# Local attention weights zeroed behind the exponential instead of masked ahead of it, with a finer PSUM plan and a shorter routing chain

## What was changed

The mask products ahead of the local scores are dropped. The exponential then runs on all scores, and the weights outside the window are zeroed in place: of the first half of a unit by VectorE, as a minimum with a tile that holds 0 or 3e38, of the second half by GpSimd, with two selects and a memset. The maxima keep their mask products. PSUM is planned by banks: units take turns on two slots of two banks, side jobs on two single banks, so projections, norms and back transposes are cut in halves. In the opening, parts are stored as each projection is ready, the first units wait for q and k2 but not for k, the maxima of batch 0 come later, and 64 products whose result is not used run ahead of the first unit. In the routing some steps are merged or dropped, one product goes to GpSimd, and 32 comparisons become two wide ones.

```diff
-    jobs = [("feat", 0, 0, 0), ("kweight", 0, 0, 0), ("turn", 0, 0, 0), ("k2weight", 0, 0, 0), ("qk", 0, 0, 0),
-            ("turn", 1, 0, 0), ("k2", 0, 0, 0), ("qk", 1, 0, 0), ("k2", 1, 0, 0), ("v", 0, 0, 0)]
+    opening = [("feat", 0, 0, 0), ("kweight", 0, 0, 0), ("turn", 0, 0, 0), ("k2weight", 0, 0, 0), ("proj", 0, 0, 0),
+               ("proj", 0, 1, 0), ("turn", 1, 0, 0), ("proj", 0, 2, 0), ("proj", 1, 0, 0), ("proj", 1, 1, 0),
+               ("proj", 1, 2, 0), ("v", 0, 0, 0)]
+    jobs = [(*job, k % 6) for k, job in enumerate(opening)]
+    side = [4]
+
+    def extra(kind, b, n):
+        jobs.append((kind, b, n, 0, side[0]))
+        side[0] = 9 - side[0]
+
     for b in range(B):
-        before, after, ahead = b > 0, b + 1 < B, b + 2 < B
+        behind, after, ahead = b > 0, b + 1 < B, b + 2 < B
         for n in range(UNITS):
-            jobs += [("unit", b, n, 0), ("unit", b, n, 1)]
-            if b == 0 and n < 4:
-                jobs += [("max", 0, 2 * n, 0), ("max", 0, 2 * n + 1, 0)]
-            if n == (0 if before else 4):
-                jobs.append(("negmax", b, 0, 0))
-            if n == 0 and ahead:
-                jobs.append(("turn", b + 2, 0, 0))
-            if n in (1, 3) and before:
-                jobs.append(("norm", b - 1, n // 2, 0))
-            if n == 2 and ahead:
-                jobs.append(("qk", b + 2, 0, 0))
-            if n == 4 and ahead:
-                jobs.append(("k2", b + 2, 0, 0))
-            if n == 5 and before:
-                jobs.append(("back", b - 1, 0, 0))
-            if n == 6 and after:
-                jobs.append(("v", b + 1, 0, 0))
-            if n == 7 and before:
-                jobs.append(("out", b - 1, 0, 0))
+            jobs += [("unit", b, n, 0, 0), ("unit", b, n, 1, 2)]
+            late = 0 if behind else 1
+            if n == 0 and behind:
+                extra("negmax", b, 0)
+            if n == late and ahead:
+                extra("turn", b + 2, 0)
+            if n in (1, 3) and behind:
+                for half in range(2):
+                    extra("norm", b - 1, n - 1 + half)
+            if n == 2 + late and ahead:
+                extra("proj", b + 2, 0)
+                extra("proj", b + 2, 1)
+            if n == 4 + late:
+                if ahead:
+                    extra("proj", b + 2, 2)
+                if after:
+                    extra("v", b + 1, 0)
+            if n == 5 and behind:
+                extra("back", b - 1, 0)
+                extra("back", b - 1, 1)
+            if n == 7 and behind:
+                extra("out", b - 1, 0)
+            if b == 0 and 2 <= n < 8:
+                jobs += [("max", 0, m, 0, 4) for m in ((n - 2,) if n < 6 else (2 * n - 8, 2 * n - 7))]
+            if b == 0 and n == 8:
+                extra("negmax", 0, 0)
             if n >= 8 and after:
-                jobs.append(("max", b + 1, n - 8, 0))
-    jobs += [("norm", B - 1, 0, 0), ("norm", B - 1, 1, 0), ("back", B - 1, 0, 0), ("out", B - 1, 0, 0)]
-    return [(*job, k % SLOTSC) for k, job in enumerate(jobs)]
+                jobs.append(("max", b + 1, n - 8, 0, 4))
+    for kind, count in (("norm", 4), ("back", 2), ("out", 1)):
+        for n in range(count):
+            extra(kind, B - 1, n)
+    return jobs
...
+    AWAKE = 64
...
-        sc = ctx.enter_context(nc.psum_tensor("scores", [P, SLOTSC, 1024], F32))
+        sc = ctx.enter_context(nc.psum_tensor("scores", [P, 6, T], F32))
...
+        limit = sb("limit", [P, NW, WIN])
...
+            store_all(0)
+            sp.wait_ge(stored[0], SPLIT)
+            load_k2(0)
+            load_q(0)
+            sp.wait_ge(k2_loaded[0], LOADED)
+            sp.wait_ge(q_loaded[0], LOADED)
             sp.wait_ge(pads_s, 1)
-            for b in range(2):
-                store_qk(b)
-                store_k2(b)
-                sp.wait_ge(stored[b], SPLIT)
-                load_k2(b)
-                load_qk(b)
-                if b == 0:
-                    sp.wait_ge(qk_loaded[0], LOADED)
+            load_k(0)
+            sp.wait_ge(k_loaded[0], LOADED)
+            store_all(1)
+            sp.wait_ge(stored[1], SPLIT)
+            load_k2(1)
+            load_q(1)
+            sp.wait_ge(pads_s, 2)
+            load_k(1)
             for b in range(B):
                 negmax(b)
                 if b + 2 < B:
-                    store_qk(b + 2)
-                    store_k2(b + 2)
+                    store_all(b + 2)
                     sp.wait_ge(stored[b % 2], SPLIT * (b // 2 + 2))
                     sp.wait_ge(exped, scores_read(b, NL - 1, 1))
                     load_k2(b + 2)
                     sp.wait_ge(exped, scores_read(b, NU - 1, 1))
-                    load_qk(b + 2)
+                    load_q(b + 2)
+                    load_k(b + 2)
...
+            ch.link(nc.gpsimd.memset(limit[:], 3.0e38))
+            ch.link(nc.gpsimd.affine_select(out=limit[0:WIN], in_=limit[0:WIN], compare_op=ALU.is_ge, fill=0.0, base=0,
+                                            pattern=[[0, NW], [-1, WIN]], channel_multiplier=1))
+            ch.link(nc.gpsimd.affine_select(out=limit[WIN:], in_=limit[WIN:], compare_op=ALU.is_ge, fill=0.0, base=0,
+                                            pattern=[[0, NW], [1, WIN]], channel_multiplier=-1))
+            nc.gpsimd.memset(limit[0:WIN, 0, :], 0.0).then_inc(limit_s, 1)
...
+                if kind == "unit" and n >= NL and a == 1:
+                    pool.wait_ge(exped, scores_read(b, n, 1))
+                    w = prob[:, n % RP, 1, :].rearrange("p (h w q) -> p h w q", h=2, w=NW)
+                    ch.link(nc.gpsimd.affine_select(out=w, in_=w, compare_op=ALU.is_ge, fill=0.0, base=WIN,
+                                                    pattern=[[0, 2], [0, NW], [1, WIN]], channel_multiplier=-1))
+                    ch.link(nc.gpsimd.affine_select(out=w, in_=w, compare_op=ALU.is_ge, fill=0.0, base=0,
+                                                    pattern=[[0, 2], [0, NW], [-1, WIN]], channel_multiplier=1))
+                    nc.gpsimd.memset(w[0:WIN, :, 0, :], 0.0).then_inc(cut_s, 1)
...
-                if kind == "qk":
-                    act.wait_ge(qk_s, b + 1)
-                    if b >= 2:
+                if kind == "proj":
+                    act.wait_ge(proj_s, 3 * b + n + 1)
+                    if b >= 2 and n == 0:
                         act.wait_ge(stored[u], SPLIT * (b // 2))
-                    nc.scalar.activation(parts[:, u, 0:2, 0, :], ps.rearrange("p (n t) -> p n t", n=2), ACT.Copy)\
-                        .then_inc(qk1_s, 1)
-                if kind == "k2":
-                    act.wait_ge(k2_s, b + 1)
-                    nc.scalar.activation(parts[:, u, 2, 0, :], ps[:, 0:T], ACT.Copy).then_inc(k21_s, 1)
+                    nc.scalar.activation(parts[:, u, n, 0, :], ps, ACT.Copy).then_inc(part1_s, 1)
...
+            def limit_weights(b, n):
+                if (b, n) == (0, NL):
+                    dve.wait_ge(limit_s, 1)
+                dve.wait_ge(exped, scores_read(b, n, 0))
+                w = prob[:, n % RP, 0, :].rearrange("p (h t) -> p h t", h=2)
+                V.tensor_tensor(w, w, limit[:].rearrange("p w q -> p (w q)").unsqueeze(1).broadcast_to([P, 2, T]),
+                                ALU.min).then_inc(limited, 1)
...
-            V.memset(ks[0][:], 1.0)
+            V.memset(ks[0][:], 1.0).then_inc(pads_s, 1)
...
+                if kind == "unit" and a == 0 and unit_no(b, n) and (n - 1) % NU >= NL:
+                    limit_weights(*divmod(unit_no(b, n) - 1, NU))
...
-            free = [None] * SLOTSC
-
-            def take(slot, reader, value):
-                if free[slot]:
-                    pe.wait_ge(*free[slot])
+            free = [None] * 6
+
+            def take(bank, banks, reader, value):
+                for used in {free[k] for k in range(bank, bank + banks)} - {None}:
+                    pe.wait_ge(*used)
                     pe.sem_inc(pe_go, 1)
-                free[slot] = (reader, value)
+                free[bank:bank + banks] = [(reader, value)] * banks
...
             def win_scores(u, j, a, slot):
                 p = j + 4 * a
-                for f, n in ((0, 1), (1, NW - 1)):
-                    for hh in range(2):
-                        eye = identb[half_of(hh), half_of(hh)].unsqueeze(1).broadcast_to([HALF, n, WIN])
-                        nc.tensor.matmul(sc[:, slot, T * hh + WIN * f:T * hh + WIN * (f + n)], maskq[half_of(hh), f, :], eye,
-                                         start=f == 0, stop=False, skip_group_check=True)
                 for w in range(NW):
                     for hh in range(2):
                         rows = slice(HALF * hh, HALF * hh + ROWS + PARTS)
-                        at = T * hh + WIN * w
-                        mm = nc.tensor.matmul(sc[:, slot, at:at + WIN], ks[u][rows, T * p + WIN * w:T * p + WIN * w + P],
```

(122 more changed lines are left out.)

167 lines of the change are left out of this document (77 added, 90 removed).

## The computation

```python
def _L0_attn_a_ref(x, norm_w, Wq, Wk, Wv, Wqf, Wkf, Wout):    # 16 heads of 8, WINDOW = 64
    h = rmsnorm(x, norm_w)
    q, k, v = h @ Wq, h @ Wk, h @ Wv                            # each split into 16 heads
    q_phi, k_phi = taylor_feature_map(q @ Wqf), taylor_feature_map(k @ Wkf)
    lin = linear_attention_causal(q_phi, k_phi, v)
    # sliding_window_attention(q, k, v):
    allowed = (t[None, :] <= t[:, None]) & (t[None, :] >= t[:, None] - WINDOW)
    scores = jnp.where(allowed, einsum('bqhd,bkhd->bhqk', q, k) * scale, -jnp.inf)
    win = softmax(scores) @ v
    return x + concatenate([lin, win], -1) @ Wout

def _L0_ffn_ref(hidden_states, router_w, router_b, w1, w2):     # 8 experts
    logits = x @ router_w + router_b
    max_prob, max_ind = max(softmax(logits)), argmax(softmax(logits))
    y = silu(a) * g @ w2[e]          # a, g = split(x @ w1[e]), e = max_ind of the token
    return y * max_prob
```

## The kernel as it stood

| what | before |
|---|---|
| time, median of 3 runs | 908.51 us (905.87 to 908.57) |
| profiled execution, its own time | 906.6 us |
| its span in the trace | 904.9 us |
| TensorE matmul busy | 705.3 us (78%) |
| VectorE busy | 492.2 us (54%) |
| ScalarE busy | 407.9 us (45%) |
| GpSimd busy | 394.9 us (44%) |

### Its profile

How to read it: one execution, slowest core, us unless ns; L and a number is a source line. 1 busy time by engine, 2 the same in 40 slices (tenths; PEclk the granted TensorE clock), 3 DMA queues, 4 the chain that set the end, 5 groups by cost and what they waited for, 6 DMA issues and landing times. The chain is left out here.

```text
span 904.9 us, 23409 instructions
## 1 busy us (share of the span) xinstructions
PE 705.3 (78%) x9043; PEld 495.8 (55%) x9043; DVE 492.2 (54%) x1104; ACT 407.9 (45%) x577; POOL 394.9 (44%) x646
## 2 busy tenths in 40 slices
PE   3178898988888889994827999960898472999994
PEld 2033445454545455544817999950444371899994
DVE  6964635454545442514594555533599658455552
ACT  1047666767676667781203333311665111333331
POOL 4665151514242424342205666621596410566662
PEclk9669999999999998998557999995899655899998
DMA  4876443534353432001972222204000315222220
GB/s 118 192 179 166 90 128 73 143 76 128 73 144 74 125 92 43 8 2 40 266 162 60 65 66 68 65 25 105 0 1 0 65 30 95 71 62 63 66 64 2
DMA packets 67499, 74.50 MB, mean 82 GB/s; under 512 B 11643, under 2 KB 60413, under 8 KB 65088
## 3 DMA queue, kind: packets, MB, share of 16 engines
q1 hardware_dynamic: 59856, 57.81, 26.7%
q0 software_dynamic: 6240, 14.93, 6.0%
q10 hardware_dynamic: 1296, 0.27, 0.2%
HBM read 40.63 MB, written 32.80 MB: 81 GB/s over the span
## 5 line engine op out<-in xcount | busy, mean ns | idle before, releaser
L447 ACT ACTIVATE prob<-scores 128x768 f32<-128x768 f32 (+1 forms) x192 | 164.8, 883 | 74.8 <-PE scores L588 73.7
L395 POOL TENSOR_SCALAR_AFFINE_SELECT prob<-prob 128x256 f32<-128x256 f32 x256 | 104.4, 424 | 213.4 <-ACT prob L447 211.6
L1122 PE MATMUL ffn_up<-ffn_xTs,ffn_w1c 128*128 128x128 f32 x1248 | 156.2, 279 | 0.9 <-DVE ffn_xTs L1093 0.9
L1122 PEld LDWEIGHTS ffn_up<-ffn_xTs,ffn_w1c 128*128 128x128 f32 x1248 | 149.4, 196 | 1.5 <-issue 1.5
L637 PE MATMUL acc<-prob,vpad 128*32 128x64 f32 (+4 forms) x3072 | 128.5, 297 | 11.4 <-issue 10.2
L1033 POOL DMA_INDIRECT ffn_xt<-ffn_xn_dram,tokens x78 | 76.4, 980 | 97.2 <-SPq L999 74.1
L1068 ACT ACTIVATE ffn_sa<-ffn_up 128x512 f32<-128x512 f32 x78 | 46.6, 597 | 156.8 <-PE ffn_up L1122 156.8
L558 DVE TENSOR_REDUCE mx<-scores 128x8 f32<-128x1024 f32 x64 | 77.9, 1223 | 64.1 <-PE scores L618 63.4
L1133 PE MATMUL ffn_y_ps<-w2s,ffn_hgT 128*128 x624 | 90.0, 287 | 4.1 <-DVE ffn_hgT L1104 2.0
L588 PE MATMUL scores<-qs,k2s 48*128 48x256 bf16 (+3 forms) x512 | 69.4, 311 | 30.3 <-DMA ks<-parts_dram 22.8
L1133 PEld LDWEIGHTS ffn_y_ps<-w2s,ffn_hgT 128*128 128x128 f32 x624 | 75.5, 191 | 22.0 <-issue 21.8
(11 more groups left out here) (221 smaller groups left out, 1106.0 us busy)
## 6 DMA issues: line engine op xcount, KB each, us to landing
parts_dram<-parts SPq DMA_DIRECT2D x144, 128.0 KB, 1.9
k2s<-parts_dram SPq DMA_DIRECT2D x16, 384.0 KB, 4.6
qs<-parts_dram SPq DMA_DIRECT2D x16, 384.0 KB, 4.5
ks<-parts_dram SPq DMA_DIRECT2D x16, 384.0 KB, 4.6
ffn_xn_dram<-xn SPq DMA_DIRECT2D x8, 516.0 KB, 9.3
ffn_xn_dram<-X SPq DMA_DIRECT2D x8, 512.0 KB, 9.8
w1s<-in_L_ffn_w_dram SPq DMA_DIRECT2D x8, 512.0 KB, 6.8
w2s<-in_L_ffn_w_dram SPq DMA_DIRECT2D x8, 256.0 KB, 7.2
```

The lines of the kernel that those rows point to most:

```text
L395: sel = nc.gpsimd.affine_select(out=m, in_=m, compare_op=ALU.is_ge, fill=0.0, base=0, pattern=[[0, 2], [1, P]], channel_multiplier=-1)
L447: nc.scalar.activation(prob[:, n % RP, a, :].rearrange("p (h n) -> p h n", h=2)[:, :, 0:w], ps.rearrange("p (h n) -> p h n", h=2)[:, :, 0: ...
L1122: mm = nc.tensor.matmul(up[:, s % 2, a, P * k:P * k + P], w1c[:, s % 2, a, P * k:P * k + P], xT[:, s % R, :], start=True, stop=True)
```

## A guess before measuring

The prediction took TensorE to bound the attention stage. Mask products 25, start 8 and routing 10 summed to 43 us, of which waits should take a few back: 867 us, range 850 to 887.

## Timing with the edit

Slower: a run takes 0.55% more time than it did.

The changed kernel took 913.38 us (median of 20 runs), the kernel before 908.09 us beside it. The ratio is 1.0055, with a 95% interval of 1.0036 to 1.0075: slower by about 5 us, where 867 us was forecast. The profiled execution took 912.25 us, with a span of 910.2 us. One execution of the changed kernel took 1339.56 us; it is left out of the ratio.

What follows compares the result with a forecast made beforehand.

Steps and rivals of the forecast that it cites:

- The term for the mask products: Attention stage: all 64 half units of mask products, 0.39 us each, make 25 us on TensorE's path, gained by dropping them.
- That delay should stay hidden: Attention stage: GpSimd's cut, 3.5 us a unit, stays hidden because the sums run three units later, about 9 us.
- The start: Opening: about 5 us from the earlier start and 5 us from the clock, less waits for negated maxima: 8 us.
- The routing: Both routing stages: moved, dropped and merged VectorE steps and two wide comparisons give 5 us each, 10 us for both.
- The rival named in the forecast: Attention stage: GpSimd's selects at half speed beside VectorE, 7 us a unit, batches lose some 10 us: about 940 us; slower 0.04.

Runs made afterwards that it cites:

- The exchange alone: The kernel before with only its mask products replaced by the cuts on VectorE and GpSimd; slots, opening and routing as before: 926.62 us, ratio 1.0210.

## Review

### Why the prediction was wrong

The main cause: GpSimd's half of the cut, the two selects and the memset that zero the weights outside the window in one half of each local unit, costs some 18 to 20 us, and dropping the mask products gives 7.5 us in the old plan and nothing that shows in the new one. With GpSimd's cut alone left out, so that those weights stay in, the changed kernel takes 893.43 us instead of 913.38 (18 us by the ratios to the kernel before, 0.9853 and 1.0055); with the mask products back and no cuts it takes 893.46 us. The exchange alone, in the otherwise unchanged old kernel, makes that slower by 2.1%, 926.62 against 907.57 us.

**The term for the mask products was mis-sized.** The forecast took TensorE as the bound of the attention stage, since it is busy 106 of 120 us, and counted the 25 us in which it was busy with mask products as 25 us of time. Left out of the old kernel without any replacement, they give 7.5 us (899.21 against 906.68 us; 5.5 to 11.5 us by the interval of the ratio). Under the new bank plan, without cuts, leaving them out gives nothing that shows (895.49 against 893.46 us, from two and four runs). Much of the 25 us was never on the path: the four mask products of a half unit take 0.39 us, but the scores behind them start 0.23 us after their start, and a unit's scores take 0.44 us less without them, some 14 us in all. Of that, a part returns as waits and as a lower clock. TensorE's waits for which the profile shows no other engine ("issue") grow by 4.1 us in the old plan, and by 11 us in the new one, from 21.1 to 32.1 us. The granted clock falls too: over the whole span it is 0.879 on average in six executions without the products and 0.884 in nine with them, which by 0.5% of 900 us is an estimated 5 us. What lies behind the waits put down to issue was not tried.

**"That delay should stay hidden" failed.** The price of the cut on GpSimd was about right: 3.5 us a unit was forecast, and 1435 and 1556 ns for the selects and 0.20 us for the memset were measured. But it does not stay hidden behind the three units that lie between scores and sums, and it does harm in two ways.

The first is its effect on VectorE. A 128x1024 select alone takes 1.15 us; beside VectorE's minimum it takes 2.05 us. A minimum alone takes 1.22 us, and up to 2.07 us beside a select. Four normalising instructions, which the change doesn't touch, take 1.11 us in the old kernel and 3.13 us beside the selects. The forecast laid the engines' times side by side as if each ran alone. The page SBUF — State Buffer of the Trainium skill says in its section "SBUF: two separate sides" that VectorE and GpSimd share a pair of ports as an exclusive lock, held for a whole instruction, for VectorE's instructions with two SBUF inputs or in a 2-port mode. The trace agrees in the main: the select of 2.05 us began 0.17 us into a minimum of 1.21 us, and the rest of that minimum and 1.15 us would make 2.19 us.

VectorE is then late with the reduction of the maxima. Their two PSUM banks exist only once in the new plan, so TensorE waits: 19.3 us in all for these reductions, against 7.6 us without GpSimd's cut, with VectorE's minimum still there, and 3.3 us with the mask products back and no cuts. Behind a wait of 2.8 us its products take 0.60 us instead of 0.41, with the granted clock at 0.59 on average. With the normalising moved next to GpSimd's short selects, and no work taken away, the wait falls to 5.7 us and the time to 904.01 us, about 7 us less than the changed kernel; a part of that can be the place of the four instructions and not their slowing.

The second is its lateness for the sums, in the last batch: its local units have no maxima between them, are shorter than GpSimd's cut, and TensorE waits up to 2.19 us for a unit and goes on at clock 0.50. From the transposed maxima of that batch to VectorE's last sum of the stage takes 53.2 us with GpSimd's cut and 45.1 us without.

By the two traces, with GpSimd's cut and without, the spans differ by 17.0 us: 5.0 us in batches 1 to 6 (277.5 and 272.5 us), 8.1 us in the last batch, 0.9 us ahead of them, and 3.0 us between the token numbers of the two routings, where nothing is cut and whose cause is open. So the last batch holds more of the loss than the collisions in the batches before, as far as two single executions tell. The kernel with GpSimd's cut and without VectorE's minimum was not run, so how much of the 18 to 20 us needs both is open.

**The start did not gain 8 us.** The first unit does begin 9.7 us sooner, more than the 5 us forecast, but the maxima of batch 1 are transposed 6.2 us later than before (104.8 instead of 98.6 us). The warm clock is lost: TensorE does 14 us of products whose result is not used, then nothing for 4 us, and the granted clock is 0.50 from 44 to 48 us. The transposed maxima of batch 1 come 65.5 us behind the first unit instead of 49.6. In the three runs of the new plan without GpSimd's cut they come 63.0 to 65.7 us behind it, so most of those 15.9 us belong to the new order of the opening (waits of 3.1 us for the normalised tokens, of 2.6 us for the split of a projection, of 2.0 us for the negated maxima) and not to the cuts. No run undid the opening alone, so its parts are read from the trace and not shown by a run.

**The routing gave 7 us instead of 10.** The dropped steps went as counted. One wide comparison takes 2.28 us at best, as forecast (2.4 us), but the two of a routing take 6.57 us, no less than the 32 narrow ones: GpSimd's product, 4.26 us from 474.82 us on, runs at the same time, and one comparison took up to 4.37 us. That this is the same contention is argued here from the trace alone.

**The rival named in the forecast was half right.** The forecast's way to a slower kernel had GpSimd's selects at half speed beside VectorE, with 7 us a unit, each batch following GpSimd and 940 us in all. The slowing is there, but as single meetings (1.15 to 2.05 us) and 3.2 us a unit; TensorE waits for GpSimd's cut only with the last batch, from 384 us on; elsewhere the harm went through VectorE, and the gain that it was set against was 7.5 us and not 25 even in the old plan.

### What to carry to other kernels

Before work is moved from TensorE to GpSimd and VectorE at once, look at which of VectorE's instructions will then run beside GpSimd's long ones, those that the change doesn't touch included, and at who waits for them; a run that leaves one engine's new work out prices it. Busy time of the busiest engine is not what its removal gives: read in the order of time how far the instructions push the next ones back, leave them out of the old kernel with nothing in their place, and measure that first. Put a side job that meets such an instruction where the other engine's instructions are short: here the one moved line, that of the normalising, was worth about 7 us.

### What the runs showed of the hardware

- Instructions of VectorE and GpSimd that work in SBUF held each other up: the 128x1024 select took 1.15 or 2.05 us, the minimum over 128x1024 took 1.22 or 2.07 us, four 128x128 normalising instructions took 1.11 or 3.13 us. VectorE's reductions from PSUM took 1.19 to 1.23 us in all cases, also beside a select.
- Products of TensorE overlapped: four mask products took 0.39 us, and the products behind them started 0.23 us after their start. 256 such products, busy for 25 us, gave 7.5 us in one plan when they were left out and nothing that shows in the other.
- Two waits of TensorE, of 2.83 and 2.19 us, were followed by the clock's lower level: the granted clock was 0.59 on average from 148 to 152 us, and 0.50 from 415 to 425 us.
